# Inverse Legendre product: table as the stationary operand, without the transpose behind it, and half of it between the mode products

## Chip, cores and metric

The kernel runs on one core of one Trainium2 chip. The metric is device time in microseconds (us) of one execution.

## What is computed

Two blocks, each a spatial convolution and a token mixture of experts, on x of 4 images, 32 rows, 32 columns and 64 channels. The change lies in the first convolution, a spherical one: a Fourier transform along a row of 64 values, a Legendre product over the 32 latitudes, a complex product of 32 modes with learned weights, and the way back. The step that changes is the second Legendre product, `xf_out`:

```python
xf = jnp.fft.rfft(x, axis=-1) * (2.0 * jnp.pi / nlon)
x_spec = jnp.einsum('lmt,bctm->bclm', pct * w, xf)
...
out_block = jnp.einsum('bilm,iolm->bolm', x_spec[:, :, :ml, :mj], wc[:, :, :ml, :mj])
...
xf_out = jnp.einsum('lmt,bclm->bctm', pct, out_spec)
out = jnp.fft.irfft(xf_out, n=nlon, axis=-1) * nlon
```

After it come a layer norm, a mixture of 16 experts with two chosen, a 3x3 convolution, and a second mixture of 8 experts.

## The kernel before

The program is written by hand: each engine has its own list of instructions, in order, and semaphores say what each waits for (`pe.wait_ge(comb_d, 5)` holds TensorE until the semaphore `comb_d` has been raised five times). Nothing schedules anything else.

The stretch around the change runs so, on arrays of 128 partitions in f32:

- TensorE makes the mode products (L511): 32 modes, for each of the two halves `hi` of the latitudes four products of 32 stationary columns and 64 streamed columns, into PSUM tensor PC for `hi` 0 and PA for `hi` 1. After each eighth mode it raises `mode_ps`, so eight times.
- For each of the eight groups ScalarE takes two scaled copies (L854, L855) and VectorE one combination (L1217, `combine`), which writes the complex product to `U` and raises `comb_d`.
- TensorE makes the inverse Legendre product (L522, `legendre_back`), a quarter of 8 modes at a time. U is stationary (64 columns), the table Gm streams (128 columns). Each quarter writes 512 columns of PC. ScalarE copies them to `Zl` (L858, `spectrum_back`), TensorE transposes them into PA (L530, `turn_back`), and ScalarE copies that to `Z` (L862, `spectrum_out`).
- When all of Z is there, TensorE transposes it (L659), ScalarE copies (L922), TensorE makes the inverse Fourier product (L667), and VectorE adds it to the residual (L1304).

In f32 every product stands as two weight loads and two matmuls in the trace, and is counted there as two rows; a transpose is one. So L522, with 64 products, has 128 rows of matmul and 128 of weight load.

Beside this VectorE, once its eighth combination is done, prepares the weights of what follows, in order: the largest magnitudes of the first experts' weights w1 (L288, waiting for their load), POOL's reduction over the partitions (L1050), the scales (L297 to L302), nine steps on the convolution's weights (L268 to L281), the low half of the gate weights (L309), the magnitudes of w2 (L288 again), POOL's reduction, and scales. POOL then clears the edges of the convolution's operand (L1060, L1063; it waits for `z_ps` too) and computes the root of the layer norm (L1033, L1034). On ScalarE the high half of w1 (L819, `high_half(S_W1)`) stands between the copies of the spectrum, and waits for the first scales.

SP issues the loads of w1, w2 and the other expert weights when the fourth group of mode products is done.

Of the kernel before, what the change touches and what calls it, by code (L numbers as in the profile page):

```python
# [13 lines left out]
ACT = mybir.ActivationFunctionType  # L14
X = mybir.AxisListType.X

P = 128
B, H, W, C = 4, 32, 32, 64
# [8 lines left out]
CH = 512  # L27
# [56 lines left out]
def build(nc, t, out):  # L84
    ctx = ExitStack()
    with ctx:
        def sb(name, shape, dt=F32):
            return ctx.enter_context(nc.sbuf_tensor(name, shape, dt))

        def sem(name):  # L90
            return ctx.enter_context(nc.semaphore(name))
# [3 lines left out]
        Wm = [sb(f"Wm{i}", [P, NM * 2 * C // 2]) for i in range(LP)]  # L95
# [17 lines left out]
        eye, eye16 = sb("eye_sb", [P, P]), sb("eye16", [P, P], F16)  # L113
# [38 lines left out]
        Gm = regG[:, :].rearrange("p (h m k) -> p h m k", h=2, m=NM)  # L152
        PB = regU[:, :].rearrange("p (m b l) -> p m b l", m=NM, b=B)
        U = regU[:, :].rearrange("p (h m x) -> p h m x", h=2, m=NM)
# [2 lines left out]
        Z = regF[:, :].rearrange("p (o m c) -> p o m c", o=H, m=NM)  # L157
        Zp = regF[:, :].rearrange("p (j k) -> p j k", k=P)
        ZT = Wm[6][:, :].rearrange("p (j k) -> p j k", k=P)
        Zl = Wm[2][:, :].rearrange("p (j k) -> p j k", k=P)  # L160
        pfw = Wm[7][:, 0:NM * NM].rearrange("p (m l) -> p m l", m=NM)
        piv = Wm[6][:, :].rearrange("p (x k) -> p x k", k=W)
        w1r = Wm[0][:, :]
# [24 lines left out]
        PA = ctx.enter_context(nc.psum_tensor("PA", [P, 4 * CH], F32))  # L188
        PC = ctx.enter_context(nc.psum_tensor("PC", [P, 4 * CH], F32))
# [19 lines left out]
        inv_ok, piv_in = sem("inv_ok"), sem("piv_in")  # L209
        xt_ps, xt_ok, xf_ps, xf_ok = sem("xt_ps"), sem("xt_ok"), sem("xf_ps"), sem("xf_ok")  # L210
        spec_ps, spec_a, spec_d = sem("spec_ps"), sem("spec_a"), sem("spec_d")
        mode_ps, comb_a, comb_d = sem("mode_ps"), sem("comb_a"), sem("comb_d")
        z_ps, z_ok = sem("z_ps"), sem("z_ok")
        zl_ps, zl_ok = sem("zl_ps"), sem("zl_ok")
        zt_ps, zt_ok, conv0_ps, conv0_ok = sem("zt_ps"), sem("zt_ok"), sem("conv0_ps"), sem("conv0_ok")
        amax_ok, amaxr_ok, scale_ok = sem("amax_ok"), sem("amaxr_ok"), sem("scale_ok")
        w_hi, w_lo = sem("w_hi"), sem("w_lo")
# [233 lines left out]
        def _(pe):  # L451
            mm = nc.tensor.matmul
# [36 lines left out]
            for m in range(NM):  # L489
                for r in range(2):  # L490
                    col = (m * 2 + r) * B * LP
                    for q in range(LQ):
                        last = mm(PA[32 * q:32 * q + 32, col:col + B * LP], XF[:, 2 * m + r, :],  # L493
                                  PB[:, m, :, q * LP:(q + 1) * LP], start=True, stop=True)
                if m % 8 == 7:
                    last.then_inc(spec_ps, 1)

            for hi in range(2):
                px = PC if hi == 0 else PA
                if hi == 1:  # L500
                    pe.wait_ge(spec_a, 4)
                    pe.wait_ge(spec_d, 4)
                for lo in range(GL):
                    pe.wait_ge(wm_in[hi * GL + lo], 16)
                for m in range(NM):
                    if hi == 0 and m % 8 == 0:
                        pe.wait_ge(spec_a, m // 8 + 1)
                        pe.wait_ge(spec_d, m // 8 + 1)
                    for lo in range(GL):
                        lp = hi * GL + lo  # L510
                        last = mm(px[32 * lo:32 * lo + 32, m * C:(m + 1) * C],  # L511
                                  Lb[:, lp, m].rearrange("p q x -> p (q x)"), Wm[lp][:, m * C:(m + 1) * C],
                                  start=True, stop=True)
                    if m % 8 == 7:
                        last.then_inc(mode_ps, 1)

            def legendre_back(k):
                pe.wait_ge(comb_d, 5 + k)
                for j in range(4 * k, 4 * k + 4):
                    for hi in range(2):  # L520
                        for odd in range(2):
                            last = mm(PC[C * odd:C * odd + C, j * P:(j + 1) * P], U[:, hi, 2 * j + odd, :],  # L522
                                      Gm[:, hi, 2 * j + odd, :], start=(hi == 0), stop=(hi == 1))
                last.then_inc(zl_ps, 1)

            def turn_back(k):

                pe.wait_ge(zl_ok, k + 1)
                for j in range(4 * k, 4 * k + 4):
                    last = nc.tensor.transpose(PA[:, j * P:(j + 1) * P], Zl[:, j, :], eye[:, :])  # L530
                last.then_inc(z_ps, 1)

            pe.wait_ge(inv_ok, 4)
            legendre_back(0)
            legendre_back(1)
            turn_back(0)
            legendre_back(2)
            turn_back(1)
            legendre_back(3)
            turn_back(2)  # L540
            turn_back(3)


            def m0_take(u):
# [180 lines left out]
            for k in range(4):  # L725
                last = mm(PC[0:C, 0:B], msum[:, k, :], tab[:, C_MEAN:C_MEAN + B], start=(k == 0), stop=(k == 3))
# [49 lines left out]
        def _(act):  # L776
            acti = nc.scalar.activation
# [37 lines left out]
            def high_half(i):  # L815

                raw, out16 = wsplit[i]
                act.wait_ge(scale_ok, next(n + 1 for n, (_, end) in enumerate(batches) if i < end))
                acti(out16[0], raw, ACT.Copy, scale=sc[:, i:i + 1]).then_inc(w_hi, 1)  # L819
# [27 lines left out]
            for k in range(8):  # L847
# [5 lines left out]
                tm = (xc if k % 2 == 0 else sq)[0].rearrange("p a c -> p (a c)").rearrange("p (m r o) -> p m r o", m=8, r=2)  # L853
                acti(tm[:, :, 0, :], v[:, :, 1, :], ACT.Copy, scale=tab[:, C_NB:C_NB + 1])  # L854
                acti(tm[:, :, 1, :], v[:, :, 0, :], ACT.Copy, scale=tab[:, C_PB:C_PB + 1]).then_inc(comb_a, 1)  # L855
            def spectrum_back(k):
                act.wait_ge(zl_ps, k + 1)
                acti(Zl[:, 4 * k:4 * k + 4, :].rearrange("p j k -> p (j k)"), PC[:, k * CH:(k + 1) * CH], ACT.Copy).then_inc(zl_ok, 1)  # L858

            def spectrum_out(k):  # L860
                act.wait_ge(z_ps, k + 1)
                acti(Z[:, :, 8 * k:8 * k + 8, :].rearrange("p o m c -> p m c o"),  # L862
                     PA[:, k * CH:(k + 1) * CH].rearrange("p (m c o) -> p m c o", m=8, c=2), ACT.Copy).then_inc(z_ok, 1)

            spectrum_back(0)
            spectrum_back(1)
            high_half(S_W1)
            high_half(S_GW)
            spectrum_back(2)
            spectrum_out(0)  # L870
            spectrum_back(3)
            for k in range(1, 4):
                spectrum_out(k)


            def ln_root_(u):
# [131 lines left out]
            for n in range(16):  # L1008
                b, k = n % 8 // 2, n % 2
# [480 lines left out]
```

## Time and profile before

| | |
|---|---|
| device time, median of 3 runs | 392.45 us (391.64 to 393.19) |
| profiled execution: span from first to last instruction | 389.5 us |
| what lies around the span, taken against the median | 2.95 us |
| TensorE busy | 298.7 us, 77% |
| VectorE busy | 276.4 us, 71% |
| GpSimd (POOL) busy | 211.5 us, 54% |
| ScalarE busy | 193.3 us, 50% |

The profile has no time of its own for the profiled execution beside its span, so the median stands for it. Busy shares are over the whole span. The stretch that changes is short, from some 50 to 76 us, and its limits are its own. Starts are in us from the span's start; the mean time of one instruction is in ns.

### The profile page before, as it was taken

What the parts mean: (1) busy time and instruction counts of PE and PEld (TensorE: products, weight loads), DVE (VectorE), ACT (ScalarE), POOL (GpSimd) and SP (SyncE); (2) the same over time, 40 slices, a digit from 0 to 9 for tenths busy, and PEclk for the clock granted to TensorE, in tenths of its full rate; (3) what the DMA queues carried; (4) which work ended last, traced back from release to release, by engine and by line L of the source; (5) the groups of instructions that cost most, each with busy time, mean ns of one, the idle gap of its engine ahead of it and who ended that gap; (6) DMA issues with size and microseconds to landing.
All of it is one profiled execution on the core that took longest, in us unless ns stands there. A gap on an engine that the chain in (4) does not pass through costs nothing.

```text
span 389.5 us, 8077 instructions
## 1 busy us (share of the span) xinstructions
PE 298.7 (77%) x3134; PEld 152.3 (39%) x3134; DVE 276.4 (71%) x525; ACT 193.3 (50%) x283; POOL 211.5 (54%) x189
## 2 busy tenths in 40 slices
PE   1753549745996488999989999899999996549950
PEld 1653538632432122333334333244332356536540
DVE  5864234868993398789975888945899557665496
ACT  2696333734552423555554455463555644354840
POOL 6940000230392177897978778696579951073063
PEclk9995596986999669999999999999999999955995
DMA  6985561000694015745139344066343000000002
GB/s 195 374 324 199 191 242 63 3 0 0 245 361 157 0 55 190 277 138 193 76 111 322 134 168 138 9 225 261 109 162 109 1 2 0 2 0 3 3 30 81
DMA packets 14845, 50.16 MB, mean 129 GB/s; under 512 B 2644, under 2 KB 3544, under 8 KB 13400
## 3 DMA queue, kind: packets, MB, share of 16 engines
q1 hardware_dynamic: 14808, 49.66, 35.3%
q8 instruction: 24, 0.39, 0.4%
q14 instruction: 13, 0.11, 0.1%
HBM read 48.34 MB, written 1.31 MB: 127 GB/s over the span
## 4 chain that ended last, share of the span: by engine, by line
PE 37%; DVE 16%; ACT 4%; issue 3%; DVEq 0%; ACTq 0%
PE PC L647 11%; PE PA L633 6%; PE PA L634 5%; PE PC L599 3%; PE PA L637 3%; PE PA L638 3%; DVE Wm L1335 2%; DVE stats L1149 1%; PE PC L637 1%; PE PC L638 1%; ACT Wm L951 1%; DVE stats L1156 1%; DVE stats L1150 1%; PE PC L557 1%; DVE Wm L1151 1%
## 5 line engine op out<-in xcount | busy, mean ns | idle before, releaser
L1076 POOL TENSOR_TENSOR regL<-Wm 128x512 f32<-128x512 f32 x114 | 149.8, 1345 | 52.7 <-issue 28.3
L951 ACT ACTIVATE Wm<-PA,inv 128x512 f32<-128x512 f32 x128 | 87.0, 687 | 86.7 <-PE PA L634 86.3
L1335 DVE SCALAR_TENSOR_TENSOR Wm<-PA,inv,Wm 128x512 f32<-128x512 f32 x86 | 62.9, 744 | 29.6 <-ACT Wm L951 21.8
L647 PE MATMUL PC<-regL,w 128*64 128x512 f32 x256 | 70.4, 631 | 2.8 <-ACT regL L906 2.8
L633 PE MATMUL PA<-regL,w1s 128*128 128x512 f16 x128 | 50.3, 393 | 0.7 <-ACT Wm L951 0.5
L634 PE MATMUL PA<-regL,w1s 128*128 128x512 f16 x128 | 49.7, 388 | 0.0
L637 PE MATMUL PA<-regL,w2s 128*128 128x512 f16 x86 | 33.6, 391 | 12.8 <-DVE Wm L1335 12.8
L1335 DVE SCALAR_TENSOR_TENSOR Wm<-PC,inv,Wm 128x512 f32<-128x512 f32 x42 | 31.3, 744 | 11.1 <-ACT Wm L951 10.2
L633 PEld LDWEIGHTS PA<-regL,w1s 128*128 128x128 f16 x128 | 12.7, 100 | 57.0 <-ACT Wm L951 44.0
L638 PE MATMUL PA<-regL,w2s 128*128 128x512 f16 x86 | 33.6, 391 | 0.0
L1050 POOL PARTITION_ALL_REDUCE amaxr<-amax x3 | 1.1, 376 | 56.5 <-DVE amax L288 49.1
L647 PEld LDWEIGHTS PC<-regL,w 128*64 128x64 f32 x256 | 13.1, 137 | 31.0 <-issue 23.2
L477 PE MATMUL PA<-eye_sb 128*128 128x128 f32 x88 | 15.9, 346 | 8.0 <-DMA tab<-in_table 8.0
L557 PE MATMUL PC<-eye,xs 128*128 128x128 f16 x96 | 8.6, 242 | 16.0 <-DVE xs L1168 8.9
L637 PEld LDWEIGHTS PA<-regL,w2s 128*128 128x128 f16 x86 | 8.6, 100 | 26.5 <-DVE Wm L1335 17.2
L782 ACT ACTIVATE Wm<-Wm 128x512 f32<-128x512 f32 x12 | 7.5, 629 | 20.9 <-DVE Wm L1151 20.9
L477 PEld LDWEIGHTS PA<-eye_sb 128*128 128x128 f32 x88 | 14.3, 251 | 8.5 <-DMA tab<-in_table 8.0
L1033 POOL TENSOR_SCALAR stats<-stats 128x8 f32<-128x8 f32 x10 | 2.7, 271 | 27.3 <-DVE stats L1156 20.6
L1034 POOL TENSOR_TENSOR stats<-stats,mhalf 128x8 f32<-128x8 f32 x10 | 16.5, 1650 | 0.8
L637 PE MATMUL PC<-regL,w2s 128*128 128x512 f16 x42 | 16.2, 385 | 0.7 <-DVE Wm L1335 0.7
L638 PE MATMUL PC<-regL,w2s 128*128 128x512 f16 x42 | 15.9, 379 | 0.0
L1178 DVE COPY regL<-PA 32x512 f32<-32x512 f32 x8 | 8.1, 1017 | 10.6 <-PE PA L493 10.6
(219 smaller groups left out, 549.8 us busy)
## 6 DMA issues: line engine op xcount, KB each, us to landing
Wm<-gate_rows SPq DMA_DIRECT2D x63, 512.0 KB, 4.3
Wm<-in_modes SPq DMA_DIRECT2D x8, 1024.0 KB, 8.5
Wm<-in_w SPq DMA_DIRECT2D x2, 1024.0 KB, 6.3
res<-in_x SPq DMA_DIRECT2D x4, 256.0 KB, 3.8
Wm<-in_pct_inv SPq DMA_DIRECT2D x1, 1024.0 KB, 7.8
out<-res SPq DMA_DIRECT2D x4, 256.0 KB, 2.5
Wm<-in_pct_fwd SPq DMA_DIRECT2D x1, 512.0 KB, 5.8
w<-in_w SPq DMA_DIRECT2D x1, 512.0 KB
```

The costliest lines, as they stand in the source:

```text
L477: mm(PA[:, 3 * CH:3 * CH + P], eye[:, :], eye[:, :], start=True, stop=True)
L557: last = nc.tensor.transpose(M0[:, j * P:(j + 1) * P], xs[:, j].rearrange("p a c -> p (a c)"), eye16[:, :])
L599: last = mm(M1[:, i * P:(i + 1) * P], XC[dw][:, t0 + i + dh, :], cvs[:, tap].rearrange("p a c -> p (a c)"), start=(tap == 0), stop=(tap == ...
L633: mm(h1p[u % 2], w1s[:, 0, ws], x, start=True, stop=False)
L634: mm(h1p[u % 2], w1s[:, 1, ws], x, start=False, stop=True).then_inc(h1_ready, 1)
L637: mm(h2p[u % 3], w2s[:, 0, ws], x, start=True, stop=False)
L638: mm(h2p[u % 3], w2s[:, 1, ws], x, start=False, stop=True).then_inc(h2_ready, 1)
L647: last = mm(yp[C * half:C * half + C, :], w3[:, e, :], hid[(2 * it + half) % HSL], start=(e == 0), stop=(e == E0 - 1))
L951: acti(ssb[u % 4], h1p[u % 2], ACT.Silu, scale=inv[:, S_W1:S_W1 + 1]).then_inc(silu_ok, 1)
L1034: nc.gpsimd.tensor_tensor(rstd[i], var[i], mhalf[:, :], ALU.pow).then_inc(ln_rs, 1)
L1076: nc.gpsimd.tensor_tensor(hid[u % HSL], tsb[u % 4], gbc[it % RING][:, half * CH:(half + 1) * CH], ALU.mult).then_inc(hid_ok, 1)
L1335: v.scalar_tensor_tensor(out=tsb[u % 4], in0=h2p[u % 3], scalar=inv[:, S_W2:S_W2 + 1], in1=ssb[u % 4], op0=ALU.mult, op1=ALU.mult).then_in ...
```

## The change

In the product the operands change places: the table `Gm` (128 columns) is now stationary, and `U` streams (64 columns). The result comes out with the latitudes on the partitions, so that the copy to `Zl`, the transposes and their semaphores go; `spectrum_out` reads PC instead of PA. The first two quarters move from behind the mode products to between them: after mode 15 and mode 23 of the second half.

```diff
+            def legendre_back(k):
+                pe.wait_ge(comb_d, 5 + k)
+                for m in range(8 * k, 8 * k + 8):
+                    for hi in range(2):
+                        last = mm(PC[:, m * C:(m + 1) * C], Gm[:, hi, m, :], U[:, hi, m, :],
+                                  start=(hi == 0), stop=(hi == 1))
+                last.then_inc(z_ps, 1)
...
                     if m % 8 == 7:
                         last.then_inc(mode_ps, 1)
-
-            def legendre_back(k):
-                pe.wait_ge(comb_d, 5 + k)
-                for j in range(4 * k, 4 * k + 4):
-                    for hi in range(2):
-                        for odd in range(2):
-                            last = mm(PC[C * odd:C * odd + C, j * P:(j + 1) * P], U[:, hi, 2 * j + odd, :],
-                                      Gm[:, hi, 2 * j + odd, :], start=(hi == 0), stop=(hi == 1))
-                last.then_inc(zl_ps, 1)
-
-            def turn_back(k):
-
-                pe.wait_ge(zl_ok, k + 1)
-                for j in range(4 * k, 4 * k + 4):
-                    last = nc.tensor.transpose(PA[:, j * P:(j + 1) * P], Zl[:, j, :], eye[:, :])
-                last.then_inc(z_ps, 1)
-
-            pe.wait_ge(inv_ok, 4)
-            legendre_back(0)
-            legendre_back(1)
-            turn_back(0)
+                    if hi == 1 and m == 15:
+                        pe.wait_ge(inv_ok, 4)
+                        legendre_back(0)
+                    if hi == 1 and m == 23:
+                        legendre_back(1)
+
             legendre_back(2)
-            turn_back(1)
             legendre_back(3)
-            turn_back(2)
-            turn_back(3)
...
-            spectrum_back(0)
-            spectrum_back(1)
+            spectrum_out(0)
+            spectrum_out(1)
             high_half(S_W1)
             high_half(S_GW)
-            spectrum_back(2)
-            spectrum_out(0)
-            spectrum_back(3)
-            for k in range(1, 4):
-                spectrum_out(k)
+            spectrum_out(2)
+            spectrum_out(3)
```

On TensorE, from the Legendre product on the way in (L493) to the first transpose of Z, the order before was (a row is a line, operation, output and operands with the moving one first, the output's partitions by the streamed columns, and how many in a row; an f32 product counts once here):

```order
9 L493 MATMUL PA<-regU,regF 32x32 x256
10 L511 MATMUL PC<-Wm,regL 32x64 x128
11 L511 MATMUL PA<-Wm,regL 32x64 x128
12 L522 MATMUL PC<-regG,regU 64x128 x32
13 L530 MATMUL PA<-eye_sb,Wm 128x128 x4
14 L522 MATMUL PC<-regG,regU 64x128 x16
15 L530 MATMUL PA<-eye_sb,Wm 128x128 x4
16 L522 MATMUL PC<-regG,regU 64x128 x16
17 L530 MATMUL PA<-eye_sb,Wm 128x128 x8
18 L659 MATMUL PA<-eye_sb,regF 128x128 x8
```

The same place of the changed kernel, where L491, L517, L500 and L647 are what L493, L511, L522 and L659 were:

```order
9 L491 MATMUL PA<-regU,regF 32x32 x256
10 L517 MATMUL PC<-Wm,regL 32x64 x128
11 L517 MATMUL PA<-Wm,regL 32x64 x64
12 L500 MATMUL PC<-regU,regG 128x64 x16
13 L517 MATMUL PA<-Wm,regL 32x64 x32
14 L500 MATMUL PC<-regU,regG 128x64 x16
15 L517 MATMUL PA<-Wm,regL 32x64 x32
16 L500 MATMUL PC<-regU,regG 128x64 x32
17 L647 MATMUL PA<-eye_sb,regF 128x128 x8
```

The 16 transposes are gone, and 32 of the 64 Legendre products stand ahead of the last 64 and the last 32 mode products.

On ScalarE, behind the last pair of scaled copies, the order before was (L858 is the copy to Zl, L862 the copy to Z, L819 the high halves of w1 and of the gate weights):

```order
34 L858 ACTIVATE Wm<-PC 128x512 x2
35 L819 ACTIVATE w1s<-Wm,sc 128x2048
36 L819 ACTIVATE gws<-gwr,sc 128x16
37 L858 ACTIVATE Wm<-PC 128x512
38 L862 ACTIVATE regF<-PA 128x16x32
39 L858 ACTIVATE Wm<-PC 128x512
40 L862 ACTIVATE regF<-PA 128x16x32 x3
41 L922 ACTIVATE Wm<-PA 128x512 x3
```

and is now (L846 is the copy to Z, L807 the high halves, L903 what L922 was):

```order
34 L846 ACTIVATE regF<-PC 128x16x32 x2
35 L807 ACTIVATE w1s<-Wm,sc 128x2048
36 L807 ACTIVATE gws<-gwr,sc 128x16
37 L846 ACTIVATE regF<-PC 128x16x32 x2
38 L903 ACTIVATE Wm<-PA 128x512 x3
```

Four copies are gone; two of the four that are left stand ahead of the high halves and two behind. VectorE's, POOL's and SP's lists keep their order.

## Rows read from the trace of the kernel before

**Rows 1.** The stretch in order of time: start, us, engine, line, operation, count, idle.

```profile
44.62 3.33 PE L511 MATMUL PC<-Wm,regL 128*32 128x64 f32 x127 [3.01 <-issue]
...
50.99 0.49 PE L511 MATMUL PA<-Wm,regL 128*32 128x64 f32 x18
...
52.75 1.99 PE L511 MATMUL PA<-Wm,regL 128*32 128x64 f32 x128 [1.26 <-issue]
...
54.54 0.75 DVE L1217 SCALAR_TENSOR_TENSOR regU<-PA,tab,xc 128x512 f32<-128x512 f32 x1 [1.75 <-ACT xc L855]
...
55.43 0.75 DVE L1217 SCALAR_TENSOR_TENSOR regU<-PA,tab,sq 128x512 f32<-128x512 f32 x1
...
59.22 3.21 PE L511 MATMUL PA<-Wm,regL 128*32 128x64 f32 x110 [4.48 <-issue]
...
62.35 4.53 PEld L522 LDWEIGHTS PC<-regG,regU 128*64 128x64 f32 x64 [0.17 <-issue]
```

**Rows 2.** By stretch: length, busy PE, PEld, DVE, ACT, POOL; clock, DMA share, GB/s.

```profile
52.75:54.75 2.00, 1.99 (x128) 1.84 (x128) 0.25 (x2) 1.03 (x3) 0.00 (x0) 1.00 0.87 369
54.75:57.70 2.95, 0.00 (x0) 0.00 (x0) 1.29 (x2) 0.65 (x2) 0.00 (x0) 1.00 1.01 411
57.75:59.20 1.45, 0.00 (x0) 0.00 (x0) 0.00 (x0) 0.00 (x0) 0.00 (x0) 0.50 0.91 362
59.22:62.35 3.13, 3.13 (x110) 2.96 (x109) 0.71 (x1) 0.84 (x2) 0.00 (x0) 0.50 0.06 18
...
64.60:67.05 2.45, 2.45 (x46) 2.28 (x42) 1.81 (x3) 0.60 (x1) 0.38 (x1) 1.00 0.00 0
```

**Rows 3.** DMA queues of the whole execution: packets, MB, share.

```profile
q8 instruction: 24, 0.39, 0.4%
```

**Rows 4.** VectorE, POOL and what waits for them, in order of time.

```profile
63.35 0.75 DVE L1217 SCALAR_TENSOR_TENSOR regU<-PA,tab,sq 128x512 f32<-128x512 f32 x1 [0.95 <-ACT sq L855]
64.01 2.28 DVE L288 TENSOR_REDUCE amax<-Wm 128x1 f32<-128x2048 f32 x1
...
74.26 2.28 DVE L288 TENSOR_REDUCE amax<-Wm 128x1 f32<-128x2048 f32 x1
...
76.63 0.38 POOL L1050 PARTITION_ALL_REDUCE amaxr<-amax  x1 [6.64 <-DVE amax L288]
...
78.16 0.69 DVE L1304 TENSOR_TENSOR res<-res,PA 128x512 f32<-128x512 f32 x1 [0.40 <-PE PA L667]
...
85.73 0.19 POOL L1033 TENSOR_SCALAR stats<-stats 128x8 f32<-128x8 f32 x1 [6.48 <-issue]
...
87.74 0.69 DVE L1163 TENSOR_TENSOR xh<-xc,stats 128x512 f32<-128x512 f32 x1 [2.15 <-POOL stats L1034]
...
92.73 0.61 PE L633 MATMUL PA<-regL,w1s 128*128 128x512 f16 x1 [0.18 <-DVE w1s L309]
```

**Rows 5.** ScalarE and TensorE after the Legendre product, in order of time.

```profile
69.73 0.29 ACT L819 ACTIVATE gws<-gwr,sc 128x16 f16<-128x16 f32 x1
...
72.63 2.80 ACT L862 ACTIVATE regF<-PA 128x512 f32<-128x512 f32 x3
...
75.58 1.06 PE L659 MATMUL PA<-eye_sb,regF 128*128 128x128 f32 x8 [2.13 <-ACT regF L862]
```

**Rows 6.** Three f32 products on TensorE, in order of time: prices by shape.

```profile
67.64 1.97 PE L522 MATMUL PC<-regG,regU 128*64 128x128 f32 x32
...
79.65 1.06 PE L667 MATMUL PA<-idft_sb,Wm 128*128 128x128 f32 x8
...
345.03 0.99 PE L726 MATMUL PC<-tab,Wm 128*64 128x4 f32 x8 [0.67 <-DVE Wm L1298]
```

**Rows 7.** Durations by line, ns least/median/greatest: L667, L726.

```profile
L667 PE MATMUL PA<-idft_sb,Wm x32: 275/275/377, 76.9 to 82.4; 128*128 128x128 f32 x32
...
L726 PE MATMUL PC<-tab,Wm x8: 240/248/248, 345.0 to 345.8; 128*64 128x4 f32 x8
```

**Rows 8.** L726 alone by stretch: length, busy PE, PEld, clock, DMA share, GB/s.

```profile
345.00:345.90 0.90, 0.87 (x8) 0.90 (x8) 0.50 0.00 0
```

More of the change, by code:

```diff
@@ L159, in build @@
         ZT = Wm[6][:, :].rearrange("p (j k) -> p j k", k=P)
-        Zl = Wm[2][:, :].rearrange("p (j k) -> p j k", k=P)
         pfw = Wm[7][:, 0:NM * NM].rearrange("p (m l) -> p m l", m=NM)
@@ L213, in build @@
         z_ps, z_ok = sem("z_ps"), sem("z_ok")
-        zl_ps, zl_ok = sem("zl_ps"), sem("zl_ok")
         zt_ps, zt_ok, conv0_ps, conv0_ok = sem("zt_ps"), sem("zt_ok"), sem("conv0_ps"), sem("conv0_ok")
@@ L855, in _ @@
                 acti(tm[:, :, 1, :], v[:, :, 0, :], ACT.Copy, scale=tab[:, C_PB:C_PB + 1]).then_inc(comb_a, 1)
-            def spectrum_back(k):
-                act.wait_ge(zl_ps, k + 1)
-                acti(Zl[:, 4 * k:4 * k + 4, :].rearrange("p j k -> p (j k)"), PC[:, k * CH:(k + 1) * CH], ACT.Copy).then_inc(zl_ok, 1)
             def spectrum_out(k):
@@ L862, in spectrum_out @@
                 acti(Z[:, :, 8 * k:8 * k + 8, :].rearrange("p o m c -> p m c o"),
-                     PA[:, k * CH:(k + 1) * CH].rearrange("p (m c o) -> p m c o", m=8, c=2), ACT.Copy).then_inc(z_ok, 1)
-            spectrum_back(0)
-            spectrum_back(1)
+                     PC[:, k * CH:(k + 1) * CH].rearrange("p (m c o) -> p m c o", m=8, c=2), ACT.Copy).then_inc(z_ok, 1)
+            spectrum_out(0)
+            spectrum_out(1)
             high_half(S_W1)
             high_half(S_GW)
-            spectrum_back(2)
-            spectrum_out(0)
-            spectrum_back(3)
-            for k in range(1, 4):
-                spectrum_out(k)
+            spectrum_out(2)
+            spectrum_out(3)
             def ln_root_(u):
```

## The prediction

> **What bounds the stretch now.** I read the stretch from 44 to 93 us in order of time first, then the clock and the DMA share by stretches, then the prices of f32 products.
>
> TensorE does not run freely there. Its mode products come in portions of 127 or 128 rows, and ahead of each portion it stands still for 1.26, 3.01 and 4.48 us on "issue", that is, on nothing that the profile shows [rows 1]. A portion of 128 matmuls and 128 weight loads is 256 instructions. The instruction queue moved 0.39 MB in 24 packets, so about 16 KB each [rows 3]. I read the gaps as waits for the next 16 KB of instructions, and the longest one agrees: from 54.75 to 59.20 us the DMA engines are full (share 1.01 and 0.91, with the expert weights on their way) while TensorE does nothing [rows 2]. In that gap the granted clock falls from 1.0 to 0.5, and the last 110 rows, from 59.22 to 62.35 us, run at half clock; it is back at 1.0 by 64.60, TensorE being busy all the while [rows 2].
>
> Who needs the end of the mode products? VectorE. Its eighth combination starts at 63.35 and it goes straight into the magnitudes of w1 at 64.01 (the reader should see that this row has no idle time). From there on it is one chain: a first reduction of POOL's, VectorE's steps up to the magnitudes of w2 at 74.26, POOL's second reduction at 76.63, its clears up to 79.25, then 6.48 us on "issue", the root of the layer norm at 85.73, for which VectorE stands 2.15 us (87.74), and the first expert matmul at 92.73 [rows 4]. Nothing in this chain waits for the inverse Legendre product: of the transform, VectorE waits 0.40 us at 78.16, and POOL's path passes that by, as VectorE stands for POOL 2.15 us further on.
>
> ScalarE's copies and the transposes, which the change removes, lie beside that chain. They end at 75.43, and TensorE starts the next step at 75.58 [rows 5].
>
> **The change part by part.** *Removed:* four copies to Zl and 16 transposes. They are on the side path, so they are worth at most the 0.40 us at 78.16, and by the chain above nothing. If that cover were gone, the side path would count: it is priced in the rival on the other side.
>
> *The price of a row.* Before, 64 columns are loaded and 128 streamed, into alternating halves of the output: 32 rows in 1.97 us, so (1.97 - 0.27) / 31 = 0.055 us a row at full clock [rows 6], where 0.27 is the length of one, as L667's [rows 7]. Now 128 columns are loaded and 64 streamed, over all 128 output partitions. No row has this shape at full clock. Upper neighbour: L667 loads 128 and streams 128 in (1.06 - 0.275) / 7 = 0.112 us a row. Lower bound if loads cost nothing: half of L667's stream, 0.056. What a load costs shows in L726, which loads 64 columns and streams only 4: (0.99 - 0.248) / 7 = 0.106 us a row at a granted clock of 0.50 [rows 6 to 8], so 0.053 at full clock for 64 columns, and twice that, 0.106, for 128 columns, as an estimate. The load therefore sets the pace, and the halved stream saves nothing. I take 0.112; the bare load's 0.106 would make it 0.3 us less in all. A quarter (32 rows) then costs 3.58 us, against 1.76 before.
>
> *The move.* Up to mode 15 of the second half the program is the same, so the portions fall where they fell: 18 + 128 = 146 of the second half's 256 rows stand ahead of the 4.48 us gap [rows 1]. Mode 15 ends at row 128, so of the portion at 52.75 the last 18 rows are now Legendre rows, 17 with a separate wait in their place. TensorE reaches them at about 54.4, waits for the fifth combination (54.54 + 0.75 = 55.29), and runs 17 rows of 0.112 until 57.3. The next portion is asked for and delivered as before, so I leave it at 59.22: the remaining rows find TensorE idle for 1.9 us still.
>
> From 59.22: 15 rows of the first quarter and 32 of the second, 47 x 0.112 = 5.26 us, then or between them the same 110 mode rows. At half clock these took 3.13 us. TensorE now works for some 2 us inside what was an idle gap, so I expect the clock not to fall; at full clock 128 such rows took 1.99, so 110 take 1.71. The end of the mode products moves from 62.35 to 59.22 + 5.26 + 1.71 = 66.19, that is, by +3.84 us. The second quarter waits for the sixth combination, which was done at 56.18 already [rows 1], so it adds no wait. The portion behind has 6 us to arrive, so I count no second gap.
>
> *What is queued behind it.* ScalarE's last pair of copies, the eighth combination and with it the whole chain of [rows 4] start 3.84 us later, and nothing on the chain has slack to give. The third quarter runs from 66.2 to 69.8 and the fourth, whose combination comes at 63.35 + 0.75 + 3.84 = 67.9, to 73.4. POOL's clears need it behind their reduction at 76.63 + 3.84, so it is covered by 7 us. ScalarE: w1's high half waits for scales that are 3.84 later, ends with the gate's at 70.02 + 3.84, then two of the copies of which three took 2.80, so 1.9 us: 75.8, against 75.43 [rows 5]. VectorE reaches the first addition 3.8 us later than before, so the 0.40 us wait goes, but POOL covers that. SP's loads of the expert weights follow the fourth group, which does not move; the small load behind the eighth is late by 3.8 us and needed long after.
>
> *Sum:* +3.8 us, all of it VectorE's chain starting late. Against the span this gives 389.5 + 3.8 = 393.3, and with the 2.95 us around it 396.3. The median of the runs shown is what I measure from.
>
> *A page against the row on the gap.* The row shows 4.48 us without work ahead of a new portion. The Trainium skill (Runtime: NRT & Kernel Launch, Instruction fetch mechanics) has blocks of 16 KB or 256 instructions, and says that fetching the next one while the current runs mostly hides it. By the row the sum is +3.8; by that rule the gap would have to be something else and could go, which is the third rival below. The portions of 128 rows agree with its block size, the hiding does not.
>
> **The rivals.**
> 1. *The clock falls all the same.* It fell before in the same place, 1.45 us ahead of the restart; against it stands the work until 57.3. Then 15 rows cost 3.36 (to 62.58), 64 mode rows at 3.13 / 110 = 0.0285 cost 1.82 (to 64.40), and from about there the clock is high: 3.58 + 64 x 0.0155 = 4.57. End 69.0, +6.6: 399.1.
> 2. *Loads don't overlap with matmuls here*, 0.106 + 0.056 = 0.162 a row: 47 x 0.162 + 1.71 = 9.32, end 68.5, +6.2: 398.7. L667 speaks against it, as its load of 128 columns and its stream of 128 fit into 0.112. The Trainium skill (TensorE: Matmul & The Clock Gate, Part 3, "What overlaps and what doesn't") says that a load overlaps only with matmuls on other row groups, by which it would be so; the trace disagrees.
> 3. *The gap goes*, because the new order lets the instructions arrive in time: 55.35 + 64 x 0.112 + 1.99 = 64.5, +2.2: 394.6. Against it: the DMA engines are as full as before.
> 4. *Loads are hidden entirely*, 0.056 a row: 47 x 0.056 + 1.71 = 4.34, end 63.56, +1.2: 393.7, no change to speak of. L726 speaks against it.
> 5. *Faster: the side path decides after all.* If the first experts wait for ScalarE's copies and not for VectorE's chain, what counts is their end, 70.02 + delay + 1.9 against 75.43. That is a gain where the delay is below 3.5 us, so below about 0.105 us a row, and at 0.056 it is 2.3 us: 390.2. VectorE's 2.15 us on POOL speak against it.
>
> **How the numbers follow.** The forecast, +3.8, has 0.62 (395.3 to 397.5 for itself, by the row's price and where exactly the portion ends). Rival 1 has 0.16, rival 2 0.05, rival 3 0.08, rival 4 0.04, rival 5 0.05. About 0.5% (2.0 us) is what a measurement of this kernel tells from no change; the three runs differ by 0.4%. The forecast, rivals 1 and 2 and the upper part of 3 are slower by more: 0.86. Rival 4 and the rest of 3: 0.09. Rival 5: 0.05. The range runs from the gap's going (394.6, less 0.4 for the runs' spread) to the half clock (399.1).
>
> **What would show it.** Legendre rows 0.106 to 0.112 us apart at full clock; 17 rows of the first quarter before a gap that still ends near 59.2; a granted clock of 1.0 from 54.7 on; the last mode row near 66.2, and then w1's magnitudes, POOL's reductions, its root and the first expert matmul each 3.8 us later, at 67.9, 80.5 (the second), 89.6 and 96.6. ScalarE's last copy of the spectrum stays near 75.8. I am wrong if the mode products end less than 2 us later, if the gap moves, or if the first expert matmul does not follow VectorE.

## The result and the profile after

The changed kernel takes 401.3 us (median of 4 executions, 400.03 to 404.68), the kernel before, run beside it on the same chip, 392.82 (391.64 to 395.02). The ratio is 1.023, 95% interval 1.0174 to 1.0286. That is slower, as forecast, but by 8.5 us and not by 3.8, and above the range, whose upper end is the 399.1 of the half clock. Ratios leave out executions over 1.5% above the fastest of their kernel; where a kernel has such ones, all its times are given.

The profiled execution is one of the two longer ones, 402.35 us; its span is 400.5 us (389.5 before). The stretch that changed, in order of time (columns as in [rows 1]); L517 is the mode products, L500 the inverse Legendre product, L1198 the combination:

```profile
52.73 1.97 PE L517 MATMUL PA<-Wm,regL 128*32 128x64 f32 x110 [0.26 <-issue]
...
55.62 2.19 PE L500 MATMUL PC<-regU,regG 128*128 128x64 f32 x18 [0.93 <-DVE regU L1198]
...
58.68 2.04 PE L500 MATMUL PC<-regU,regG 128*128 128x64 f32 x14 [0.86 <-issue]
...
60.65 1.94 PE L517 MATMUL PA<-Wm,regL 128*32 128x64 f32 x64
...
62.51 7.09 PE L500 MATMUL PC<-regU,regG 128*128 128x64 f32 x32
...
69.53 1.94 PE L517 MATMUL PA<-Wm,regL 128*32 128x64 f32 x64
...
71.40 13.92 PE L500 MATMUL PC<-regU,regG 128*128 128x64 f32 x64
...
72.41 0.75 DVE L1198 SCALAR_TENSOR_TENSOR regU<-PA,tab,sq 128x512 f32<-128x512 f32 x1 [8.14 <-ACT sq L843]
73.08 2.27 DVE L286 TENSOR_REDUCE amax<-Wm 128x1 f32<-128x2048 f32 x1
```

These rows answer to [rows 1]. The first quarter splits at the portion's end, 18 rows ahead of the gap and 14 behind it. The gap itself is shorter than before, 0.86 us of idle time on "issue", and ends at 58.68. From there to 71.40 TensorE has work all the time. But 32 Legendre rows take 7.02 us (62.51 to 69.53), 0.22 a row, and the 64 behind them 13.92. The windows say why (busy PE, PEld, DVE, ACT, POOL, then the granted clock, the DMA share and GB/s):

```profile
55.62:57.80 2.18, 2.18 (x18) 2.05 (x18) 0.75 (x1) 0.00 (x0) 0.00 (x0) 1.00 1.03 410
58.70:60.00 1.30, 1.30 (x12) 1.30 (x12) 0.00 (x0) 0.00 (x0) 0.00 (x0) 1.00 0.94 384
60.05:62.50 2.45, 2.45 (x68) 2.17 (x67) 0.00 (x0) 0.00 (x0) 0.00 (x0) 0.50 0.03 13
62.51:69.53 7.02, 7.02 (x36) 6.90 (x32) 0.75 (x1) 0.84 (x2) 0.00 (x0) 0.50 0.01 4
71.40:85.30 13.90, 13.90 (x68) 13.73 (x64) 11.84 (x18) 5.80 (x7) 1.24 (x2) 0.50 0.06 19
```

The granted clock, 1.0 (2.4 GHz) through the gap, falls to 0.50 (1.2 GHz) at 60.03, *behind* the gap, 1.35 us into rows that began at 1.0, and stays there until 90.75, although TensorE is busy from 60.05 to 85.3 without a pause. Before, it fell inside the gap and was back at 1.0 by 64.60 [rows 2].

What follows, the rows that answer to [rows 4] and [rows 5] (L846 the copy to Z, L1285 the addition, L1014 the root, L621 the first expert matmul):

```profile
85.35 1.03 ACT L846 ACTIVATE regF<-PC 128x512 f32<-128x512 f32 x1 [5.32 <-PE PC L500]
85.66 0.38 POOL L1031 PARTITION_ALL_REDUCE amaxr<-amax  x1 [6.65 <-DVE amax L286]
...
86.53 1.94 PE L647 MATMUL PA<-eye_sb,regF 128*128 128x128 f32 x8 [1.21 <-ACT regF L846]
...
90.48 0.69 DVE L1285 TENSOR_TENSOR res<-res,PA 128x512 f32<-128x512 f32 x1 [3.70 <-PE PA L655]
...
95.41 0.20 POOL L1014 TENSOR_SCALAR stats<-stats 128x8 f32<-128x8 f32 x1 [7.16 <-DVE stats L1137]
...
103.07 0.61 PE L621 MATMUL PA<-regL,w1s 128*128 128x512 f16 x1 [0.19 <-DVE w1s L307]
```

The eighth combination moves from 63.35 to 72.41 (+9.06), the first expert matmul from 92.73 to 103.07 (+10.34), the span by 11.0. The 1.28 us between the first two is, as far as the rows tell, the side path: the last Legendre row now ends at 85.3, VectorE waits 3.70 us for TensorE at the first addition (0.40 before), and POOL's root waits for VectorE where before it stood on "issue". VectorE had 2.15 us on POOL to give [rows 4], so of the longer wait 3.70 - 0.40 - 2.15 = 1.15 us is felt.

### The profile page after: what moved, and what is told of

It is laid out like the page before. It is cut to its first block, busy times and chain, and to the rows that moved or that the text cites. A ratio compares the mean times of both kernels' runs of the same rounds, so it can differ in the third digit from the quotient of the medians.

```text
span 400.5 us, 8041 instructions
## 1 busy us (share of the span) xinstructions
PE 316.0 (79%) x3118; PEld 169.8 (42%) x3118; DVE 276.6 (69%) x525; ACT 191.0 (48%) x279; POOL 211.4 (53%) x189
## 4 chain that ended last, share of the span: by engine, by line
PE 36%; DVE 15%; ACT 4%; issue 3%; DVEq 0%; ACTq 0%
PE PC L635 10%; PE PA L621 5%; PE PA L622 4%; PE PC L587 3%; PE PA L625 3%; PE PA L626 3%; DVE Wm L1316 2%; PE PC L625 1%; PE PC L626 1%; DVE stats L1130 1%; ACT Wm L932 1%; PE PC L748 1%; ACT regU L992 1%; PE PA L739 1%; DVE stats L1137 1%
## 5 line engine op out<-in xcount | busy, mean ns | idle before, releaser
L621 PE MATMUL PA<-regL,w1s 128*128 128x512 f16 x128 | 50.8, 397 | 0.2 <-DVE w1s L307 0.2
L621 PEld LDWEIGHTS PA<-regL,w1s 128*128 128x128 f16 x128 | 12.8, 100 | 57.0 <-ACT Wm L932 43.9
L500 PE MATMUL PC<-regU,regG 128*128 128x64 f32 x128 | 25.2, 389 | 1.8 <-DVE regU L1198 0.9
L500 PEld LDWEIGHTS PC<-regU,regG 128*128 128x128 f32 x128 | 24.6, 300 | 2.4 <-issue 2.4
L1014 POOL TENSOR_SCALAR stats<-stats 128x8 f32<-128x8 f32 x10 | 2.7, 272 | 28.7 <-DVE stats L1137 28.4
L625 PE MATMUL PC<-regL,w2s 128*128 128x512 f16 x42 | 16.4, 389 | 0.7 <-DVE Wm L1316 0.7
```

The source lines that it names most:

```text
L500: last = mm(PC[:, m * C:(m + 1) * C], Gm[:, hi, m, :], U[:, hi, m, :], start=(hi == 0), stop=(hi == 1))
L621: mm(h1p[u % 2], w1s[:, 0, ws], x, start=True, stop=False)
L625: mm(h2p[u % 3], w2s[:, 0, ws], x, start=True, stop=False)
```

## The experiments

The result has two readings. *The shape, with its price:* the new rows, 128 columns loaded and 64 streamed ("narrow" below), are what the clock does not come back under, wherever they stand. *The place:* work between the mode products and around the gap is what makes the clock fall, whatever its shape. e1 and e2 take the change apart along that line; e3 and e4 change the streamed width.

**e1, the move alone.** The old product, with its first two quarters moved:

```diff
+                    if hi == 1 and m == 15:
+                        pe.wait_ge(inv_ok, 4)
+                        legendre_back(0)
+                    if hi == 1 and m == 23:
+                        legendre_back(1)
...
+            legendre_back(2)
             turn_back(0)
-            legendre_back(2)
+            legendre_back(3)
             turn_back(1)
-            legendre_back(3)
             turn_back(2)
             turn_back(3)
```

> The old product (U stationary, 128 streamed columns, copies and transposes kept), but its first two quarters between the mode products, as in the changed kernel. Price theory (the loss comes from the rows that load 128 and stream 64 columns, at 0.22 us each because the granted clock stays at 0.50 while they run): rows cost 0.055 us at full clock, the mode products end some 1.2 us later than before, 393 to 395 us, and the granted clock is 1.0 in the Legendre rows. Place theory (the loss comes from standing between the mode products, ahead of VectorE's chain, and the low clock is an accident of the gap): most of the loss stays, 399 us or more.

Measured: 395.6 us (392.77 to 397.19) against 390.75, ratio 1.0101 (1.0041 to 1.016). The clock fell here too, at 58.71; two windows, on either side of its return:

```profile
58.75:65.50 6.75, 5.99 (x100) 5.49 (x102) 0.75 (x1) 0.84 (x2) 0.00 (x0) 0.50 0.10 35
65.60:68.00 2.40, 2.40 (x92) 2.14 (x90) 0.00 (x0) 0.58 (x2) 0.00 (x0) 1.00 0.04 7
```

It was back at 65.54, while the old rows ran, so the time is nearer to the shape's (393 to 395) than to the place's (399 or more). The test does not part the two cleanly, as the old rows are also half as dear; what it shows is that the move by itself does not keep the clock from falling.

**e2, the shape alone**, all four quarters behind the mode products, and **e11**, the same program in one more execution, on another chip:

```diff
-                    if hi == 1 and m == 15:
-                        pe.wait_ge(inv_ok, 4)
-                        legendre_back(0)
-                    if hi == 1 and m == 23:
-                        legendre_back(1)
-
+            pe.wait_ge(inv_ok, 4)
+            legendre_back(0)
+            legendre_back(1)
```

> The new product (table stationary, no transposes, no second copies), all four quarters behind the mode products. Price theory: the mode products end where they did (62.4 us), then 128 rows of 0.22 us at a granted clock of 0.50 run to about 90, the first expert matmul comes about 15 us later than before, 405 to 408 us, so worse than the changed kernel, since the quarters no longer fill a gap. Place theory: VectorE's chain starts on time, the clock comes back at 64.6 as it did before, the quarters end at 78, and the time is 392 to 395 us.

> The narrow quarters behind the mode products once more, for a profile of the slower of its two levels (406 us). Keep theory: the granted clock is 0.50 when the quarters begin at 62 us and stays there through all 128 rows, 0.22 us each, to about 90. Should it fall on the faster level (393 us, one run in four so far), the clock is 1.0 when they begin. A clock that changes inside the quarters would speak against the theory.

Measured for e2: 393.3, 405.73, 407.33 and 407.58 us, against 390.75. Both answers came, from one program. The profiled execution is the one of 393.3; e11 took 405.81 (against 391.59), like the other three. The Legendre rows of e2 in order of time:

```profile
61.93 14.51 PE L500 MATMUL PC<-regU,regG 128*128 128x64 f32 x128
```

its windows ahead of them and in them:

```profile
58.95:61.70 2.75, 2.75 (x105) 2.75 (x107) 0.35 (x1) 0.84 (x2) 0.00 (x0) 0.50 0.06 18
61.95:76.40 14.45, 14.45 (x131) 14.35 (x128) 12.25 (x19) 5.98 (x7) 1.47 (x3) 1.00 0.07 20
```

and the same two views of e11:

```profile
62.28 27.57 PE L500 MATMUL PC<-regU,regG 128*128 128x64 f32 x128
```

```profile
59.15:62.25 3.10, 3.10 (x110) 2.96 (x109) 0.69 (x1) 0.84 (x2) 0.00 (x0) 0.50 0.05 19
62.30:89.80 27.50, 27.50 (x130) 27.36 (x128) 12.71 (x23) 5.94 (x7) 1.61 (x3) 0.50 0.04 10
```

The same 128 rows take 14.51 us, (14.51 - 0.275) / 127 = 0.112 a row, or 27.57, 0.215 a row. In e2 the clock was back at 61.72, 0.2 us before the first of them; in e11 it was not, and did not come back through 27.5 us of them without a pause (it did at 95.63, among the transposes L644 and the products L652, which stream 128 columns and began at 91.06). So the place is not needed for the loss, and what parts these two executions, 13.06 us in the rows and 12.5 in time, is whether the clock was up when the narrow rows began. Of the other three executions of e2 only the times are known. The Trainium skill (TensorE: Matmul & The Clock Gate, Part 1) has the clock follow how busy the engine has recently been; e11's trace disagrees for these rows, as an engine that was busy without a break was left at 0.50.

**e3, wider rows in the same place.** Each product streams the next mode's columns too, 128 in all; what lands beside its own columns is overwritten by the next mode's products. The eighth mode of each quarter stays at 64.

```diff
+                        n = 1 if m % 8 == 7 else 2
-                        last = mm(PC[:, m * C:(m + 1) * C], Gm[:, hi, m, :], U[:, hi, m, :],
+                        last = mm(PC[:, m * C:(m + n) * C], Gm[:, hi, m, :],
+                                  U[:, hi, m:m + n, :].rearrange("p m x -> p (m x)"),
```

> The changed kernel, but each Legendre product streams 128 columns of U (its own 64 and the next mode's, whose result the next product overwrites; the eighth of each quarter 64). Twice the streamed work for the same result. Price theory, with the load setting the pace: a row costs 0.112 us at full clock as before the edit, so nothing is lost by it, and the clock comes back to 1.0 in these rows: 395 to 398 us, faster than the changed kernel by 4 us or more. If the clock has nothing to do with these rows: the same as the changed kernel, 400 to 402 us, or slower by the longer stream.

Measured: 395.5 us (395.03 to 397.58) against 390.75, ratio 1.0116 (1.0069 to 1.0164). The stretch in order of time:

```profile
55.41 2.25 PE L501 MATMUL PC<-regU,regG 128*128 128x128 f32 x18 [0.92 <-DVE regU L1200]
...
58.95 1.77 PE L501 MATMUL PC<-regU,regG 128*128 128x128 f32 x14 [1.29 <-issue]
...
61.69 3.79 PE L501 MATMUL PC<-regU,regG 128*128 128x128 f32 x32
...
67.44 0.75 DVE L1200 SCALAR_TENSOR_TENSOR regU<-PA,tab,sq 128x512 f32<-128x512 f32 x1 [4.00 <-ACT sq L845]
```

and the windows of the gap and of what follows it:

```profile
55.40:58.90 3.50, 2.25 (x18) 2.07 (x18) 0.75 (x1) 0.00 (x0) 0.00 (x0) 1.00 0.91 375
58.95:66.40 7.45, 7.45 (x174) 7.16 (x174) 0.75 (x1) 0.84 (x2) 0.00 (x0) 1.00 0.05 14
```

A row that streams twice the columns costs no more than the narrow one at full clock, and here the clock is 1.0 from 48.1 to 89.06, through a gap at the same place. The mode products end at 66.43, where 66.19 was forecast. What this is worth in time is not shown: e3 did not run beside the changed kernel, and its ratio, 1.0116, is that of the changed kernel in e9 below, 1.0114.

**e4, wider rows behind the mode products** (e2 and e3 together).

> The new product behind the mode products, each streaming 128 columns as in the run beside it. Price theory: the clock is back at 1.0 by about 65 us, 128 rows of 0.112 end near 78, and the time is 392 to 395 us, 10 us or more under the same order with 64 streamed columns. If the clock has nothing to do with the rows: no better than the same order with 64 columns.

Measured: 393.67 us (392.53 to 395.04) against 390.75, ratio 1.0061 (1.0011 to 1.0111); no execution near 405. Its rows begin at 61.00 at half clock, and the clock rises within them, at 62.80, as two windows show:

```profile
61.00:62.75 1.75, 1.75 (x10) 1.75 (x9) 0.87 (x3) 0.84 (x2) 0.00 (x0) 0.50 0.33 69
62.85:76.30 13.45, 13.45 (x122) 13.36 (x120) 11.71 (x20) 5.17 (x5) 1.61 (x3) 1.00 0.03 11
```

That the wide rows raised it does not follow from this trace: in e2 the clock rose at 61.72 under mode rows alone.

**e5, only the first two quarters wide**, to see whether narrow rows lose the clock or only fail to regain it:

```diff
-                        n = 1 if m % 8 == 7 else 2
+                        n = 1 if m % 8 == 7 or k > 1 else 2
```

> The changed kernel with 128 streamed columns in its first two quarters alone; the last two stream 64. Keep theory (the narrow rows keep the granted clock at the level at which they begin): the first two quarters hold it at 1.0 as where all four were wide, the narrow ones run at 1.0 and 0.11 us a row to their end, and the time is that of all four wide, 394 to 397 us. Pull-down theory (narrow rows bring the clock down by themselves): the clock falls inside the third or fourth quarter, rows of 0.22 us, fourth quarter's end some 5 us later; the time is 1 to 3 us above all four wide. If the first two quarters have no part in the clock: as the changed kernel, 400 us or more.

Measured: 395.99 us (394.68 to 397.44, 10 executions) against 392.35, ratio 1.0106 (1.0078 to 1.0134). The window of the narrow third and fourth quarters (65.67 to 73.03) in its trace:

```profile
65.67:73.00 7.33, 7.33 (x71) 7.22 (x64) 5.50 (x10) 4.53 (x5) 0.94 (x2) 1.00 0.14 36
```

Here narrow rows that began at full clock kept it to their end. It is no rule: in the first trace, and in e9 below, they lost it.

**e6, e2 with 12 products ahead** that stream 128 columns of the identity into a part of PC that is overwritten later:

```diff
+            pe.wait_ge(comb_d, 5)
+            for _ in range(12):
+                mm(PC[:, 3 * CH:3 * CH + P], eye[:, :], eye[:, :], start=True, stop=True)
```

> All four narrow quarters behind the mode products, as in the run of two levels (393 and 406 us), with twelve idle products of 128 by 128 ahead of them that compute nothing needed. They cost 2.7 to 4 us on TensorE. Keep theory: the clock is at 1.0 when the narrow rows begin, each of them takes 0.11 us, and every run is at 395 to 398 us, none at 405 or more. Chance or pull-down theory: the two levels stay, some runs at 407 to 410 us.

Measured: 396.47 us (395.21 to 397.36) against 392.35, ratio 1.0114 (1.0059 to 1.0168): the Legendre rows begin 2.9 us later than in e2, and none of four executions is near 405. In its trace the clock was back at 61.71 already, before them, so it does not show that they raised it; the narrow rows behind them ran at 1.0 again, as their window shows:

```profile
64.82:79.20 14.38, 14.38 (x130) 14.27 (x128) 10.79 (x21) 5.19 (x5) 1.61 (x3) 1.00 0.01 2
```

**e7, the chain.** The forecast rests on VectorE's chain, which starts with w1's magnitudes because they stand behind the eighth combination. In e7 the kernel *before* has them, with the wait for their load, behind the sixth:

```diff
             for k in range(8):
                 combine(k)
+                if k == 5:
+                    dve.wait_ge(split_in, 32)
+                    magnitudes(dve, 0)
-            dve.wait_ge(split_in, 32)
-            magnitudes(dve, 0)
```

> The kernel before, with the magnitudes of w1 and the gate weights (2.4 us on VectorE) ahead of the seventh combination, into VectorE's wait of 5.5 us, instead of behind the eighth. Chain theory (VectorE's list from the eighth combination on sets the start of the experts): the list behind it is 2.4 us shorter, and the time 2 to 2.5 us lower than before. If TensorE's and ScalarE's way through the transform sets it: no change.

Measured: 390.39 us (388.39 to 393.64, 10 executions) against 392.35, ratio 0.9952 (0.9918 to 0.9986): 2.0 us less than the kernel before. VectorE and POOL in its trace, against [rows 4] (L288 the magnitudes, L1050 the reduction):

```profile
56.91 2.27 DVE L288 TENSOR_REDUCE amax<-Wm 128x1 f32<-128x2048 f32 x1
...
62.51 0.75 DVE L1217 SCALAR_TENSOR_TENSOR regU<-PA,tab,sq 128x512 f32<-128x512 f32 x1 [0.96 <-ACT sq L855]
...
72.77 0.38 POOL L1050 PARTITION_ALL_REDUCE amaxr<-amax  x1 [6.65 <-DVE amax L288]
77.25 0.69 DVE L1305 TENSOR_TENSOR res<-res,PA 128x512 f32<-128x512 f32 x1 [3.35 <-PE PA L667]
...
82.42 0.19 POOL L1033 TENSOR_SCALAR stats<-stats 128x8 f32<-128x8 f32 x1 [7.05 <-DVE stats L1156]
```

POOL's second reduction comes 3.86 us earlier, and the first expert matmul at 90.00, 2.73 earlier. In both, 0.84 us is not the move's: the gap was shorter in this trace (2.83 us, not 4.48), so the eighth combination itself came at 62.51 and not at 63.35. Of the other 3.02 us 1.89 reach the experts; the rest is stopped by the side path, on which VectorE now waits 3.35 us.

**e8, e3 with the same move of the magnitudes.**

> The changed kernel with all quarters wide (395.5 us) and the same move of the magnitudes. Chain theory: 2 to 2.5 us under 395.5, so 393 to 393.5, since the clears and the root of POOL still come last. If the transform's side sets it: no change, 395 to 396.

Measured: 393.53 us (391.97 to 396.55, 10 executions) against 392.35, ratio 1.0028 (0.9996 to 1.006), 2.5 us below e5, which ran beside it, with the first expert matmul at 95.08 (96.82 in e5). (e5 also has narrow rows in its last two quarters.) So the move gains about as much here as in the kernel before, 2.5 against 2.0 us, as it should where VectorE's list sets the start of the experts. It does not take away what the change costs: beside e7 this kernel still loses 3.1 us.

**e9, the changed kernel again, on another chip.**

> The changed kernel once more, beside the next one. Keep theory (narrow rows keep the granted clock at the level at which they begin, high or low): its gap ahead of the first quarter's end lets the clock fall, and the rows run at 0.22 us; 399 to 403 us. Where an execution keeps the clock at 1.0 it would give 395 to 397, as with wide quarters.

Measured: 395.6, 396.48, 396.71, 399.9 (the profiled one) and 405.57 us, against 391.59; ratio 1.0114 (1.0068 to 1.0161) without the last. Three of the five lie at the lower of the expected values, 395 to 397, and so near the forecast of 396.3; they were not traced, so it is not known whether the clock stayed up in them, and no credit goes to the forecast's reason. The traced execution lost the clock. Its rows in order of time:

```profile
58.54 3.25 PE L500 MATMUL PC<-regU,regG 128*128 128x64 f32 x14 [1.87 <-issue]
61.72 1.84 PE L517 MATMUL PA<-Wm,regL 128*32 128x64 f32 x64
63.48 3.79 PE L500 MATMUL PC<-regU,regG 128*128 128x64 f32 x32
```

and three windows, of the first 2 us of the first quarter, of the stretch from there to the second quarter, and of that quarter:

```profile
54.45:56.45 2.00, 2.00 (x18) 2.00 (x18) 0.75 (x1) 0.00 (x0) 0.00 (x0) 1.00 1.05 418
56.50:63.30 6.80, 4.93 (x76) 4.65 (x79) 0.00 (x0) 0.00 (x0) 0.00 (x0) 0.50 0.34 136
63.48:67.20 3.72, 3.72 (x41) 3.65 (x33) 0.75 (x1) 0.84 (x2) 0.00 (x0) 1.00 0.01 2
```

The clock fell at 56.49, ahead of the gap, 2.04 us into narrow rows that began at 1.0, and came back at 63.32, in the mode rows, 0.16 us before the second quarter. That quarter takes 3.72 us at 1.0, where in the first trace of the same program it takes 7.02 at 0.50.

**e10, the first two quarters narrow, the last two wide**, to see the clock come back in the third:

```diff
-                        n = 1 if m % 8 == 7 else 2
+                        n = 1 if m % 8 == 7 or k < 2 else 2
```

> The changed kernel with 64 streamed columns in its first two quarters and 128 in the last two, the reverse of the run with the first two wide. Keep theory: the first two quarters run at 0.50 as in the changed kernel, the mode products end at about 71, and the clock comes back to 1.0 inside the third quarter, though TensorE is no busier there by the records than before: 64 wide rows in 8 to 10 us, not 14. As VectorE's chain is late by then, the time stays at 398 to 402 us. Chance theory: no tie between the clock's return and the third quarter.

Measured: 398.55 us (397.23 to 399.46) against 391.59, ratio 1.0166 (1.012 to 1.0211). The place of the return was not as expected. Windows, from the fall of the clock on:

```profile
58.70:65.40 6.70, 5.63 (x81) 5.35 (x81) 0.00 (x0) 0.45 (x2) 0.00 (x0) 0.50 0.12 48
65.45:68.80 3.35, 3.35 (x31) 3.29 (x30) 0.75 (x1) 0.34 (x1) 0.00 (x0) 1.00 0.01 2
```

It came at 65.43, 0.6 us into the *narrow* second quarter, mode rows having run until 64.81. So the run says nothing of wide rows, and "narrow rows go on at the level at which they begin" fails here too: they began at 0.50 and were raised. With the two falls at 60.03 (first trace) and 56.49 (e9) that makes three exceptions, all within some 2 us of the rows' start.

## Why the prediction was wrong, step by step

**The step that failed** is the clock: "TensorE now works for some 2 us inside what was an idle gap, so I expect the clock not to fall". TensorE did work there, 2.18 us, and the clock fell all the same. It did so in all three traces with narrow rows in the first quarter (60.03, behind the gap; 56.49 in e9, ahead of it; 58.60 in e10, within it), and in none of the three with wide ones (e3, e5, e8). The time busy ahead of the gap is nearly the same, 2.25 us against 2.19 to 2.22; the gaps are 1.02 to 1.29 us against 0.86 to 1.87, so their length does not part the two groups. Three against three is what there is. e1's old rows, which also stream 128 columns, did not hold the clock through a longer gap of 2.81 us behind 1.28 us of work.

The sizes: from the gap's end to the end of the mode products the forecast had 47 x 0.112 + 1.71 = 6.97 us. The first trace has 71.40 - 58.68 = 12.72. Of the 5.75 more, 3.44 are the second quarter (7.02 for 3.58), 2.02 the mode rows (1.86 and 1.87 for 1.71), and 0.29 the first quarter's rest (1.97 for 1.68). The gap ended 0.54 earlier, which leaves +5.2 on the forecast +3.84. In the mode rows lies a slip of my own: 18 Legendre rows in the portion displace 18 mode rows, so 128 were left and not 110, worth 18 x 0.0155 = 0.28 us at full clock. The other 5.5 us are the half clock, in terms that the forecast had at full clock.

**Rival 1** had the fall, but not the length. "from about there the clock is high" took the return at 64.4 from a trace in which other rows ran [rows 2]; under narrow rows it did not come in the profiled execution, and the time lies 2.2 us above that rival's 399.1. The traced execution of e9 is what rival 1 describes: the clock back at 63.32, the mode products ended at 68.23 (rival 1: 69.0), 399.9 us.

**The other steps**, set beside e3, which has the clock that the forecast assumed, and beside both traces of the changed kernel:

| us | forecast | changed | e9 | e3 |
|---|---|---|---|---|
| gap ends | 59.22 | 58.68 | 58.54 | 58.95 |
| mode products end | 66.19 | 71.40 | 68.23 | 66.43 |
| magnitudes of w1 | 67.9 | 73.08 | 69.90 | 68.11 |
| second POOL reduction | 80.5 | 85.66 | 82.50 | 80.71 |
| root | 89.6 | 95.41 | 91.94 | 90.39 |
| first expert matmul | 96.6 | 103.07 | 98.94 | 97.38 |
| last copy to Z ends | 75.8 | 86.38 | 77.72 | 75.92 |

- *The price of a row* was right: 0.112 at full clock (e2), where PEld is busy for 14.35 and PE for 14.45 of 14.45 us. So load and stream run side by side and rival 2's 0.162 is out, and with it, for these rows, the rule of the Trainium skill (TensorE: Matmul & The Clock Gate, Part 3, "What overlaps and what doesn't") by which it was made; rival 4's 0.056 is out too.
- *The portions and the gap* held: 18 rows ahead of it (17 forecast), and it did not go (rival 3). It did shrink here, to 0.86 us of idle time.
- *The chain* held: the column of e3 follows the forecast to 0.8 us over 30 us, and with the head of the chain moved the times of e7 and e8 are 2.0 and 2.5 us lower.
- *The removed copies and transposes* are seen as a gain nowhere: e4, which lacks them and moves nothing, is 0.6% slower than before. Its rows also cost twice as much, so this is not their worth alone. Rival 5's side path does end last in the changed kernel's first trace, but to its cost: 1.28 us, because the narrow rows at half clock end at 85.3.

**What stays open:** why the clock was back just before the second quarter in e9 and not in the first trace, and ahead of the rows in one of the five executions of e2 and e11 (393.3) and not in the other four, three of which have their times alone. The same program gives both, so it isn't the order of instructions alone. The first trace and e9 differ ahead of the new rows already: the clock had risen at 53.21 in the one and at 49.67 in the other. Of the four executions of the result, the traced one and the other long one (404.68) have a mean granted clock of 0.873 and 0.869, the two of 400 us 0.902 and 0.894; what the clock did in these two was not traced. That wide rows bring it back rests on the times of e4 (none of four near 405, against four of five for e2 and e11) and on [rows 2] and e1, where old rows, which also stream 128, ran as it rose; mode rows did it in e2, e6 and e9.

## What to carry to other kernels

Price an exchange of the stationary and the moving operand by the larger of load and stream. Here 64 columns loaded and 128 streamed cost 0.055 us a row, and 128 loaded cost 0.112, whether 128 were streamed or 64: halving the stream won nothing and doubling the load doubled the price. A price taken at full clock holds only while the clock is up: price such rows at both levels, and, where the load sets the pace, try a wider stream, which here cost nothing in the row and held the clock in the three traces that have it in the first two quarters. And look for the head of the chain: moving 2.3 us of VectorE's work ahead of two combinations gained some 2 us, while no gain was seen from the 20 instructions taken from the side path.

## What had not been expected of the hardware

The idle time on "issue" at the same place of nearly the same program, which I read as a wait for instructions, differs much: 0.86 us of idle time in the changed kernel, 1.29 in e3, 2.81 in e1, 4.48 before and 5.02 in e2. The Trainium skill (Runtime: NRT & Kernel Launch, Instruction fetch mechanics) has the crossing of a 16 KB boundary mostly hidden. If the reading is right, none of these traces agrees, at a DMA share of 0.79 to 1.01 in the gap.

POOL's root of 128x8 values (L1012, 1.69 us before) took 3.68 us in e2, where VectorE's low half of w2 (two inputs from SBUF) had begun 0.22 us ahead of it:

```profile
85.32 2.35 DVE L307 SCALAR_TENSOR_TENSOR w2s<-Wm,sc,w2s 128x2048 f16<-128x2048 f32 x1
85.54 3.68 POOL L1012 TENSOR_TENSOR stats<-stats,mhalf 128x8 f32<-128x8 f32 x1
```

The extra 2 us are about what was left of VectorE's instruction (2.13). In e4 and e6 the instruction ahead of the root, 0.19 us elsewhere, took 1.82 and 2.27 and ended within 0.1 us of VectorE's. In the changed kernel POOL's root began 0.12 us ahead of VectorE's and took its 1.69. So where lateness on the side path brings POOL's root behind the start of that instruction, the root ends some 2 us later.
